# A fused decoder layer on eight cores: work moved between the queues of a scan loop, and a shorter path for its last two steps

## The chip, the cores and the metric

The kernel runs on all 8 cores of one Trainium2 chip. The metric is device time in microseconds of the slowest core. One profiled execution, on its slowest core, gives the rows below. Engines: PE is TensorE, PEld its weight loads, DVE VectorE, ACT ScalarE, POOL GpSimd, SP the queue that issues DMAs.

## The reference

One decoder layer with three parts, each followed by a layer norm, over 4 sequences of 256 tokens with 256 features:

```
x = layernorm(x + mamba(x))            # Win, conv of 4 taps, silu, dt = softplus, scan over 16 states, gate, Wout
x = layernorm(x + x @ attention)       # attention = softmax(q k^T) of ctx, q = ctx Wq + bq, k = ctx Wk + bk
x = layernorm(x + ffn(x))              # activations rounded to 8 bits, weights to -1, 0, 1 times mean |w|
# the scan:   h = exp(A dt_t) * h + dt_t * B_t * hs_t ;  y_t = sum over n of h[n] * C_t[n]
# the gate:   y = (y + hs * D) * silu(gate)
```

## The kernel before, in words

Each core computes 128 tokens (M), with the 128 before them as a prefix of the scan (T = 256). Channels stand in partitions: 512 of them are 4 chunks of 128. The scan has 32 steps; a step is one chunk and a pair of the 16 states, 128 x 512 (two states, 256 tokens each). The step's work goes over four engines:

- ScalarE: `decays` (L734), two exponentials, into a ring of 12.
- TensorE: `input_terms` (L448), two fp32 products of the transposed u (u = dt * hs) with diagonals of B, into one of 4 PSUM banks. For the last pair of each chunk (steps 7, 15, 23, 31) GpSimd makes the terms instead (L883, tile ub), from rows of B that come by DMA into Bb.
- VectorE: `scan_states` (L1037), one scan, into a ring of 8.
- GpSimd: `apply_c` (L886), h times C into hc; for step 31 VectorE does it (`last_apply_c`, L1066).
- TensorE: `sum_y` (L476), two transposing products that add hc to the y of the chunk in PSUM. It lags 4 steps.

The order of every queue is written out by hand: each engine runs its own loop over SLOTS = 0 to 35. In slot s TensorE makes the input of step s and sums step s - 4, ScalarE makes the decays of step s, GpSimd applies C to step s, and VectorE scans step s - 1. All other work is hung into these slots by the tables PE_AT, ACT_AT, POOL_AT and DVE_AT: the gate (product in slot 3, tanh in 5, `gate_silu` in 6), q and k and their attention (`query_key`, `read_qk`, `energy`, `exp_energy`, `att_transpose`, `wout_G`), the means of |w1| and |w2| (`abs_w1`, `abs_w2`, `sum_weights` with four products each, `weight_mean`), the rounding of both weights, and for each chunk `apply_gate` (z = y * g2), `z_transpose`, `read_z` and `add_z`. All queues run in order. An engine waits only by semaphores; every PSUM bank has a list of uses (BANK_USES), and a use waits for the reader of the use before it.

After the loop: last z transposed, times Wout into two accumulators (`acc_last_z`, L526), the second norm (L1076 to L1085), q in bf16 transposed, two up products, silu, rounding of h, transposes, the down products, the last norm, the store. Two runs of filler products (`fill`, L487) stand in TensorE's queue there. Ahead of the loop: the input projection, the convolution (VectorE for chunks 0 to 2, L957), silu, dt, B and C rows through DRAM to be spread over the partitions.

## Time and profile before

| | us |
|---|---|
| runs of the kernel: median, lowest, highest of 3 | 83.9, 83.16, 83.91 |
| the profiled execution's own time | 82.95 |
| its span on the slowest core (core 3) | 81.2 |
| spans of all cores | 78.3 to 81.2 |

The span runs from the first to the last instruction; 1.75 us lie around it. The loop takes it from about 18 to 62 us. Times in the rows are from the span's start. Granted clock is TensorE's share of its full speed.

### The profile page before, as it was taken

The page shows a single profiled execution, that of the slowest core. Times are in us where ns is not written, and L with a number is a line of the kernel's source. Part 1 is how long each engine was busy: PE and PEld are TensorE (multiplying, and loading weights), DVE is VectorE, ACT ScalarE, POOL GpSimd, SP SyncE. Part 2 cuts the span into 40 slices and gives each one's busy share as a digit, 9 for nine tenths or more (in the row PEclk, how much of TensorE's full clock was granted, in tenths as well). Part 3 has the DMA queues.
Part 4 walks back from the last instruction along what each step waited for, and adds up shares of the span by engine and source line. Part 5 has one row for each costly group of instructions (what it writes and reads, how often), then busy time and mean ns, then how long its engine had stood idle before and what let it go on. Part 6 is the DMA issues. An engine that isn't in the chain of part 4 may idle for free.

```text
span 81.2 us, 1231 instructions; the slowest of 8 cores (78.3 to 81.2 us)
## 1 busy us (share of the span) xinstructions
PE 70.2 (86%) x387; PEld 55.6 (69%) x387; DVE 61.7 (76%) x101; ACT 59.2 (73%) x128; POOL 45.0 (56%) x69
## 2 busy tenths in 40 slices
PE   4999499979998949999999999999999779698700
PEld 4977299858766828899898899988897454243400
DVE  1003584597899999999999999999999629649370
ACT  4247646579999909699999999999992089363630
POOL 3010896049958799646949589996698304000000
PEclk9999999999999999999999999999999999999999
DMA  1767999300999992000000000000000000000001
GB/s 5 237 179 143 297 304 326 145 9 0 88 290 274 379 384 85 0 4 0 0 0 4 8 0 0 0 0 0 0 0 0 0 8 0 0 0 0 0 0 65
DMA packets 3210, 6.56 MB, mean 81 GB/s; under 512 B 498, under 2 KB 1924, under 8 KB 2948
## 3 DMA queue, kind: packets, MB, share of 16 engines
q1 hardware_dynamic: 3060, 6.35, 27.0%
q10 hardware_dynamic: 144, 0.13, 0.5%
q8 instruction: 3, 0.05, 0.2%
q14 instruction: 3, 0.02, 0.1%
HBM read 6.34 MB, written 0.14 MB: 80 GB/s over the span
## 4 chain that ended last, share of the span: by engine, by line
ACT 33%; DMA 21%; PE 17%; DVE 15%; issue 5%; SPq 4%; POOL 2%; DVEq 0%; ACTq 0%
ACT decay L734 17%; DMA Bb<-b_rows 11%; DMA win<-in_win 8%; DVE h L1050 4%; ACT w2f L712 3%; ACT w1q L721 3%; SPq L279 3%; ACT w1f L712 2%; PE bank L351 2%; PE bank L463 2%; PE bank L361 2%; DMA c_rows<-bc_rows 2%; PE bank L483 2%; DVE hmax L1101 2%; POOL ub L883 2%
## 5 line engine op out<-in xcount | busy, mean ns | idle before, releaser
L1050 DVE TENSOR_TENSOR_SCAN h<-decay,bank 128x512 f32<-128x512 f32 x28 | 32.5, 1202 | 0.9 <-PE bank L463 0.7
L895 POOL TENSOR_TENSOR hc<-h,Cb 128x256 f32<-128x256 f32 x31 | 25.2, 826 | 7.8 <-DVE h L1050 6.6
L463 PE MATMUL bank<-diag_B,uT 128*128 128x256 f32 x112 | 28.6, 382 | 0.5 <-DVE uT L1016 0.5
L734 ACT ACTIVATE decay<-dt,negA 128x255 f32<-128x255 f32 x64 | 27.8, 501 | 0.0
L463 PEld LDWEIGHTS bank<-diag_B,uT 128*128 128x128 f32 x112 | 19.5, 190 | 2.5 <-DVE uT L1016 0.8
L483 PE MATMUL bank<-ident,hc 128*128 128x128 f32 x64 | 12.1, 277 | 1.7 <-POOL hc L895 1.5
L483 PEld LDWEIGHTS bank<-ident,hc 128*128 128x128 f32 x64 | 8.3, 141 | 4.8 <-POOL hc L895 2.3
L869 POOL TENSOR_TENSOR diag_B<-ident,bc 128x512 f32<-128x512 f32 x6 | 6.2, 1056 | 3.8 <-DVE diag_B L994 3.8
L492 PE MATMUL bank<-w1q,identb 128*128 128x512 bf16 x27 | 6.2, 379 | 0.0
L1050 DVE TENSOR_TENSOR_SCAN h<-decay,ub 128x512 f32<-128x512 f32 x4 | 5.9, 1482 | 0.0
L333 PE MATMUL bank<-xT,win 128*128 128x256 f32 x16 | 4.8, 450 | 1.2 <-DMA win<-in_win 1.1
L883 POOL TENSOR_TENSOR ub<-u,Bb 128x512 f32<-128x512 f32 x4 | 5.1, 1274 | 0.6 <-DMA Bb<-b_rows 0.6
L957 DVE SCALAR_TENSOR_TENSOR conv<-bank,vec,conv 128x255 f32<-128x255 f32 (+2 forms) x9 | 4.3, 481 | 1.3 <-ACT conv L641 0.9
L333 PEld LDWEIGHTS bank<-xT,win 128*128 128x128 f32 x16 | 3.3, 226 | 2.6 <-DMA win<-in_win 1.8
L320 PE MATMUL bank<-ones 128*128 128x128 f32 x16 | 3.8, 431 | 1.2 <-DVE ones L949 1.2
L492 PEld LDWEIGHTS bank<-w1q,identb 128*128 128x128 bf16 x27 | 2.6, 98 | 3.1
L320 PEld LDWEIGHTS bank<-ones 128*128 128x128 f32 x16 | 3.5, 330 | 1.2 <-DVE ones L949 1.2
L703 ACT ACTIVATE w2q<-w2f 128x512 bf16<-128x512 f32 x4 | 2.5, 620 | 1.9 <-DMA w2f<-in_w 1.9
L740 ACT ACTIVATE zT<-bank 128x128 f32<-128x128 f32 x4 | 1.1, 272 | 3.3 <-PE bank L512 3.3
L951 DVE TENSOR_SCALAR negA<-negA 128x64 f32<-128x64 f32 x1 | 0.2, 196 | 4.3 <-ACT negA L772 4.3
L911 POOL TENSOR_TENSOR std<-vareps,phalf 128x1 f32<-128x1 f32 x1 | 0.6, 568 | 4.5 <-DVE vareps L1082 4.5
L712 ACT ACTIVATE w2f<-w2f,winv 128x512 f32<-128x512 f32 x4 | 2.9, 729 | 0.0
(136 smaller groups left out, 110.7 us busy)
## 6 DMA issues: line engine op xcount, KB each, us to landing
w1f<-in_w SPq DMA_DIRECT2D x1, 1024.0 KB, 10.0
w2f<-in_w SPq DMA_DIRECT2D x1, 1024.0 KB, 11.1
Cb<-c_rows SPq DMA_DIRECT2D x1, 768.0 KB, 7.6
wing<-in_wing SPq DMA_DIRECT2D x1, 512.0 KB, 10.8
win<-in_win SPq DMA_DIRECT2D x3, 128.0 KB, 5.0
...
```

Of the source, the lines that this page charges most:

```text
L320: nc.tensor.matmul(bank("bc")[:, 0:P], ones[:, 0:P], ones[:, 0:P], start=True, stop=True)
L333: mm = nc.tensor.matmul(bank(name)[:, 0:T], win[:, c, k, :], xT[:, k, :], start=(k == 0), stop=(k == HK - 1))
L463: mm = nc.tensor.matmul(inputs(step).rearrange("p (j t) -> p j t", j=2)[:, :, half * M:(half + 1) * M], uT[:, c, half, :], diag_B[:, half, ...
L483: mm = nc.tensor.matmul(bank(f"y{c}")[:, 0:P], hc[:, step % HC_RING, j, :], ident[:, :], is_transpose=True, start=False, stop=(n + j == N ...
L492: nc.tensor.matmul(bank("q2T1"), identb[:, :], w1q[:, 0, 0:512], start=True, stop=True)
L712: nc.scalar.activation(w, w, ACT.Copy, scale=winv[:, which:which + 1], bias=ROUND).then_inc(wscaled_ready[which], 1)
L734: a = nc.scalar.activation(decay[:, step % DECAY_RING, j, 1:T], dt[:, c, 1:T], ACT.Exp, scale=negA[:, i:i + 1])
L869: nc.gpsimd.tensor_tensor(diag_B[:, :, n, :], ident[:, :].unsqueeze(1).unsqueeze(1).to_broadcast([P, 2, 2, P]), bc[:, :, n].unsqueeze(3).t ...
L883: nc.gpsimd.tensor_tensor(ub[:, turn % 2, :, :], u[:, c, :].unsqueeze(1).to_broadcast([P, 2, T]), Bb[:, POOL_PAIRS.index(n // 2), :, :], A ...
L895: nc.gpsimd.tensor_tensor(hc[:, step % HC_RING, :, :], h[:, step % H_RING, :, M:T], Cb[:, n:n + 2, :], ALU.mult).then_inc(hc_ready, 1)
L957: return nc.vector.scalar_tensor_tensor(out=conv[:, c, j:T], in0=bank(f"proj{c}")[:, 0:T - j], scalar=vec[:, V_CONV + c * K + K - 1 - j:V_ ...
L1050: nc.vector.tensor_tensor_scan(h[:, step % H_RING, :, :].rearrange("p j t -> p (j t)"), decay[:, step % DECAY_RING, :, :].rearrange("p j t ...
```

## The change

- The q and k reads with their bias (`read_qk`) go from VectorE's slot 9 to ScalarE's slot 9; the q/k product goes from TensorE's slot 8 to 7.
- The fourth piece of |w1| goes from VectorE's slot 1 to ScalarE's slot 6; the |w2| pieces go from ScalarE's slots 9, 10, 12, 13 to 12, 13, 14, 17.
- The four partial sums of |w| are added by GpSimd (two small additions, slots 9 and 19), and TensorE takes one product instead of four; that of w2 goes from slot 15 to 20, its mean on VectorE from 16 to 21.
- The gate's product goes ahead of the loop, its tanh to slot 4 and its silu to 5.
- The load of the identity goes behind those of win, wx, wbc and wdt; the bf16 identity is made after the convolution.
- z(0), z(1), z(2) go from VectorE's slots 12, 20, 27 to 11, 19, 26; z(3) goes from behind the loop to slot 31, for the steps up to 29. Transposes and add_z move with the tables below.
- g2 of the last chunk is transposed (slot 17), halved, and multiplied into the rows of C of the last two pairs (`gated_rows`, GpSimd slot 18). Steps 30 and 31 take these rows, their two states are added on GpSimd (late0) and VectorE (late1), and go into acc without y: late0 through the PSUM of zT3 by an identity product, late1 as a factor of Wout of its own.
- In the tail q and h are transposed in fp32 straight after the rounding addition; the subtraction and the clamp are done by the read from PSUM, into bf16 (q on VectorE instead of ScalarE; h's second half by ScalarE with a bias and no clamp).

The core of the diff:

```
--- before.py
+++ after.py
@@ -65,7 +65,7 @@
-    ["dt2", "uT1", "qk", "wsum1", "wsum2", "zT0", "attT", "zT1", "zT2", "wg", "zT3", "qT", "down"],
+    ["dt2", "uT1", "qk", "wsum1", "zT0", "g2T", "wsum2", "attT", "zT1", "zT2", "wg", "zT3", "qT", "down"],
@@ -81,18 +81,19 @@
-PE_AT = {"vG": STEPS + 1, "v": STEPS + 2, "gate": 3, "uT": {3: 1, 10: 2}, "qk": 8, "wsum1": 11, "energy": 12, "zT": {18: 0, 25: 1, 28: 2},
-         "wsum2": 15, "add_z": {21: 0, 27: 1, 30: 2}, "attT": 22, "wg": 31}
-ACT_AT = {"gate": 5, "uT": {4: 1, 11: 2}, "zT": {19: 0, 26: 1, 29: 2}, "ex": 17, "attT": 24,
-          "w2_abs": {9: 0, 10: 1, 12: 2, 13: 3}, "scale": ({15: 0, 16: 1, 18: 2, 20: 3}, {24: 0, 25: 1, 27: 2, 28: 3}),
+PE_AT = {"g2T": 17, "vG": STEPS + 1, "v": STEPS + 2, "uT": {3: 1, 10: 2}, "qk": 7, "wsum1": 11, "energy": 12, "zT": {14: 0, 26: 1, 29: 2},
+         "wsum2": 20, "add_z": {17: 0, 28: 1, 30: 2}, "attT": 24, "wg": 31}
+ACT_AT = {"g2T": 18, "gate": 4, "uT": {4: 1, 11: 2}, "zT": {15: 0, 27: 1, 30: 2}, "ex": 17, "attT": 25, "qk": 9, "w1_abs": 6,
+          "w2_abs": {12: 0, 13: 1, 14: 2, 17: 3}, "scale": ({15: 0, 16: 1, 18: 2, 20: 3}, {24: 0, 25: 1, 27: 2, 28: 3}),
...
-POOL_AT = {"ssum": 18}
-DVE_AT = {"u": {7: 2, 8: 3}, "w1_abs": {1: 3}, "g2": 6, "qk": 9, "w1_mean": 12, "energy": 13, "z": {12: 0, 20: 1, 27: 2},
-          "ssum": 17, "w2_mean": 16, "vT": STEPS - 1}
-POOL_LEAD = 3
+POOL_AT = {"ub": {4: 7, 12: 15, 20: 23, 25: 31}, "Cg": 18, "wsum": {9: 0, 19: 1}, "ssum": 18}
+DVE_AT = {"u": {7: 2, 8: 3}, "g2": 5, "w1_mean": 12, "energy": 13, "z": {11: 0, 19: 1, 26: 2, 31: 3},
+          "ssum": 17, "w2_mean": 21, "vT": STEPS - 1}
...
+LATE = 2
@@ -281,12 +284,12 @@
-            load("ident", ident[:, :], ident_d)
...
+            load("ident", ident[:, :], ident_d)
@@ -435,15 +438,13 @@
             def sum_weights(i):
...
-                name, lo, hi = f"wsum{i + 1}", i * PIECES, (i + 1) * PIECES
-                pe.wait_ge(wabs_ready[i], PIECES)
+                name, lo = f"wsum{i + 1}", i * PIECES
+                pe.wait_ge(wrow_ready, i + 1)
...
-                for at in range(lo, hi):
-                    mm = nc.tensor.matmul(bank(name)[:, 0:1], mean_of[:, :], wsum[:, at:at + 1], start=(at == lo),
-                                          stop=(at == hi - 1))
-                mm.then_inc(full(name), 1)
+                nc.tensor.matmul(bank(name)[:, 0:1], mean_of[:, :], wsum[:, lo:lo + 1], start=True,
+                                 stop=True).then_inc(full(name), 1)
...
             def input_terms(step):
@@ -475,13 +476,11 @@
             def sum_y(step):
...
-                if step < STEPS - 1:
-                    pe.wait_ge(hc_ready, step + 1)
-                else:
-                    pe.wait_ge(last_hc_ready, 1)
+                pe.wait_ge(hc_ready, step + 1)
+                last = N - 1 if step < STEPS - PAIRS else N - 1 - 2 * LATE
...
-                                          is_transpose=True, start=False, stop=(n + j == N - 1), skip_group_check=True)
+                                          is_transpose=True, start=False, stop=(n + j == last), skip_group_check=True)
...
             def fill(task):
@@ -510,6 +509,21 @@
+            def gate_transpose():
...
+                wait_free(pe, "g2T")
+                nc.tensor.transpose(bank("g2T")[:, 0:M], g2[:, DI - P:DI], ident[:, :]).then_inc(full("g2T"), 1)
...
+            def last_z_transpose():
...
+                pe.wait_ge(late_ready[0], 1)
+                wait_free(pe, f"zT{DC - 1}")
+                nc.tensor.matmul(bank(f"zT{DC - 1}")[:, 0:P], ident[:, :], late[:, 0, :], start=True, stop=False,
+                                 skip_group_check=True)
+                wait_read(pe, f"y{DC - 1}")
+                nc.tensor.matmul(bank(f"zT{DC - 1}")[:, 0:P], z[:, DC - 1, :], ident[:, :], is_transpose=True, start=False,
+                                 stop=True, skip_group_check=True).then_inc(full(f"zT{DC - 1}"), 1)
...
             def add_z(c):
...
-                    nc.tensor.matmul(bank(f"acc{a}")[:, 0:H], zT[:, DC - 1, :], wout2[:, a, :], start=False, stop=True,
+                    nc.tensor.matmul(bank(f"acc{a}")[:, 0:H], zT[:, DC - 1, :], wout2[:, a, :], start=False, stop=False,
+                                     skip_group_check=True)
+                pe.wait_ge(late_ready[1], 1)
+                for a in (1, 0):
+                    nc.tensor.matmul(bank(f"acc{a}")[:, 0:H], late[:, 1, :], wout2[:, a, :], start=False, stop=True,
...
             def q_transpose():
...
-                out = bank("qT").bitcast(BF16)
...
-                    mm = nc.tensor.transpose(out[:, k * M:(k + 1) * M], qb[:, k * P:(k + 1) * P], identb[:, :])
+                    mm = nc.tensor.transpose(bank("qT")[:, k * M:(k + 1) * M], qv[:, k * P:(k + 1) * P], ident[:, :])
...
+            gate()
...
-                if 0 <= s - LAG_Y < STEPS:
+                if 0 <= s - LAG_Y < STEPS - LATE:
...
+                    last_z_transpose()
...
-                if s == PE_AT["gate"]:
-                    gate()
...
+                act.wait_ge(ld["w1"], 16)
+                at = PIECES - 1
+                nc.scalar.activation(w1q[:, :, :].rearrange("p k f -> p (k f)")[:, piece(w1f, at)], w1f[:, piece(w1f, at)],
+                                     ACT.Abs, accum_out=wsum[:, at:at + 1]).then_inc(wabs_ready[0], 1)
...
             def abs_w2(i):
@@ -892,8 +932,31 @@
-                nc.gpsimd.tensor_tensor(hc[:, step % HC_RING, :, :], h[:, step % H_RING, :, M:T], Cb[:, n:n + 2, :],
+                if step == STEPS - LATE:
+                    pool.wait_ge(Cg_ready, 1)
+                    factor = Cg[:, 0:2, :]
+                else:
+                    factor = Cb[:, n:n + 2, :]
+                nc.gpsimd.tensor_tensor(hc[:, step % HC_RING, :, :], h[:, step % H_RING, :, M:T], factor,
...
+                if step == STEPS - LATE:
+                    pool.wait_ge(hc_ready, step + 1)
+                    nc.gpsimd.tensor_tensor(late[:, 0, :], hc[:, step % HC_RING, 0, :], hc[:, step % HC_RING, 1, :],
+                                            ALU.add).then_inc(late_ready[0], 1)
...
+            def gated_rows():
...
+                wait_read(pool, "g2T")
+                nc.gpsimd.tensor_tensor(Cg[:, :, :], Cb[:, N - 2 * LATE:N, :],
+                                        g2T[:, :].unsqueeze(1).to_broadcast([P, 2 * LATE, M]), ALU.mult).then_inc(Cg_ready, 1)
...
+            def add_partial_sums(i):
...
+                pool.wait_ge(wabs_ready[i], PIECES)
+                lo = i * PIECES
+                link(nc.gpsimd.tensor_tensor(wsum[:, lo:lo + 2], wsum[:, lo:lo + 2], wsum[:, lo + 2:lo + 4], ALU.add))
+                nc.gpsimd.tensor_tensor(wsum[:, lo:lo + 1], wsum[:, lo:lo + 1], wsum[:, lo + 1:lo + 2],
+                                        ALU.add).then_inc(wrow_ready, 1)
...
             def sum_diagonals():
...
+                if s in POOL_AT["ub"]:
+                    input_terms(POOL_AT["ub"][s])
...
+                if s in POOL_AT["wsum"]:
+                    add_partial_sums(POOL_AT["wsum"][s])
+                if s == POOL_AT["Cg"]:
+                    gated_rows()
@@ -1052,11 +1113,15 @@
             def apply_gate(c):
-                dve.wait_ge(y_summed, PAIRS * (c + 1))
+                dve.wait_ge(y_summed, PAIRS * (c + 1) - (LATE if c == DC - 1 else 0))
...
-                nc.vector.tensor_tensor(z[:, c, :], bank(f"y{c}")[:, 0:P], g2[:, c * P:(c + 1) * P],
-                                        ALU.mult).then_inc(read(f"y{c}"), 1)
+                if c < DC - 1:
+                    a = nc.vector.tensor_tensor(z[:, c, :], bank(f"y{c}")[:, 0:P], g2[:, c * P:(c + 1) * P], ALU.mult)
+                else:
+                    a = nc.vector.scalar_tensor_tensor(out=z[:, c, :], in0=bank(f"y{c}")[:, 0:P], scalar=0.5,
+                                                       in1=g2[:, c * P:(c + 1) * P], op0=ALU.mult, op1=ALU.mult)
+                a.then_inc(read(f"y{c}"), 1)
...
             def read_vT():
@@ -1067,9 +1132,12 @@
-                n = chunk(STEPS - 1)[1]
-                nc.vector.tensor_tensor(hc[:, (STEPS - 1) % HC_RING, :, :], h[:, (STEPS - 1) % H_RING, :, M:T], Cb[:, n:n + 2, :],
+                dve.wait_ge(Cg_ready, 1)
+                slot = (STEPS - 1) % HC_RING
+                nc.vector.tensor_tensor(hc[:, slot, :, :], h[:, (STEPS - 1) % H_RING, :, M:T], Cg[:, 2:4, :],
...
+                dve.wait_ge(last_hc_ready, 1)
+                nc.vector.tensor_tensor(late[:, 1, :], hc[:, slot, 0, :], hc[:, slot, 1, :], ALU.add).then_inc(late_ready[1], 1)
...
             def second_norm():
@@ -1089,11 +1157,13 @@
-                link(nc.vector.tensor_scalar(qv[:, :], xc[:, :], qscale[:, 0:1], ROUND, ALU.mult, ALU.add))
-                nc.vector.tensor_scalar(qb[:, :], qv[:, :], ROUND, 127.0, ALU.subtract, ALU.min).then_inc(q_ready, 1)
+                nc.vector.tensor_scalar(qv[:, :], xc[:, :], qscale[:, 0:1], ROUND, ALU.mult, ALU.add).then_inc(q_ready, 1)
...
             def read_q2():
...
-                nc.vector.tensor_copy(q2T[:, 0:FK // 2, :].rearrange("p k l -> p (k l)"),
-                                      bank("q2T0").bitcast(BF16)[:, 0:FK // 2 * M]).then_inc(read("q2T0"), 1)
+                nc.vector.tensor_scalar(q2T[:, 0:FK // 2, :].rearrange("p k l -> p (k l)"), bank("q2T0"), ROUND, 127.0,
```

## Rows read from the trace of the kernel before

**Rows 1.** Page: busy by engine. Stretch: its length, busy PE, PEld, DVE, ACT, POOL; clock.

```profile
PE 70.2 (86%) x387; PEld 55.6 (69%) x387; DVE 61.7 (76%) x101; ACT 59.2 (73%) x128; POOL 45.0 (56%) x69
...
46.00:62.00 16.00, 16.00 (x102) 14.03 (x100) 15.87 (x18) 15.37 (x37) 13.51 (x18) 1.00 0.00 0
```

**Rows 2.** Who waited for whom: us in total, times, longest.

```profile
POOL hc L895 <- DVE h L1050: 6.6, 13, 1.2
...
DVE h L1050 <- PE bank L463: 0.7, 1, 0.7
```

**Rows 3.** The page's costliest groups: busy, mean ns, idle before.

```profile
L1050 DVE TENSOR_TENSOR_SCAN h<-decay,bank 128x512 f32<-128x512 f32 x28 | 32.5, 1202 | 0.9 <-PE bank L463 0.7
L895 POOL TENSOR_TENSOR hc<-h,Cb 128x256 f32<-128x256 f32 x31 | 25.2, 826 | 7.8 <-DVE h L1050 6.6
...
L869 POOL TENSOR_TENSOR diag_B<-ident,bc 128x512 f32<-128x512 f32 x6 | 6.2, 1056 | 3.8 <-DVE diag_B L994 3.8
...
L883 POOL TENSOR_TENSOR ub<-u,Bb 128x512 f32<-128x512 f32 x4 | 5.1, 1274 | 0.6 <-DMA Bb<-b_rows 0.6
```

**Rows 4.** Timeline ahead of the loop: start, us, instruction, idle before and its releaser.

```profile
2.08 0.43 SPq L279 DMA_DIRECT2D ident<-in_ident  x1
...
9.83 1.13 PE L333 MATMUL bank<-xT,win 128*128 128x256 f32 x4 [1.12 <-DMA win<-in_win]
...
13.15 0.42 ACT L650 ACTIVATE hs<-conv 128x256 f32<-128x256 f32 x1 [0.63 <-DVE conv L957]
```

**Rows 5.** Timeline of the loop's first third, two waits.

```profile
30.09 0.44 PE L483 MATMUL bank<-ident,hc 128*128 128x128 f32 x2 [1.22 <-POOL hc L895]
...
34.04 0.59 ACT L676 COPY uT<-bank 128x512 f32<-128x512 f32 x1 [0.62 <-PE bank L411]
```

**Rows 6.** Timeline of VectorE in the loop.

```profile
21.64 0.66 DVE L1006 TENSOR_REDUCE wsum<-w1f 128x1 f32<-128x512 f32 x1
...
33.84 0.45 DVE L999 TENSOR_SCALAR qk<-bank,vec 128x256 f32<-128x256 f32 x1
...
34.61 3.43 DVE L1050 TENSOR_TENSOR_SCAN h<-decay,bank 128x512 f32<-128x512 f32 x3
...
48.67 3.43 DVE L1050 TENSOR_TENSOR_SCAN h<-decay,bank 128x512 f32<-128x512 f32 x3
...
53.28 3.51 DVE L1050 TENSOR_TENSOR_SCAN h<-decay,bank 128x512 f32<-128x512 f32 x3
```

**Rows 7.** Timeline of TensorE and GpSimd, slots 18 to 27.

```profile
47.02 1.03 PE L463 MATMUL bank<-diag_B,uT 128*128 128x256 f32 x4
...
48.10 0.61 PE L521 MATMUL bank<-zT,woutT 128*128 128x128 f32 x4
48.25 0.71 POOL L901 TENSOR_SCALAR diag_srec<-ident,srec 128x128 f32<-128x128 f32 x2
...
48.93 0.73 POOL L895 TENSOR_TENSOR hc<-h,Cb 128x256 f32<-128x256 f32 x1
...
55.42 0.38 PE L483 MATMUL bank<-ident,hc 128*128 128x128 f32 x2
```

**Rows 8.** Timeline of the loop's end, all engines.

```profile
61.75 0.72 POOL L895 TENSOR_TENSOR hc<-h,Cb 128x256 f32<-128x256 f32 x1 [0.24 <-DVE h L1050]
61.90 1.65 DVE L1050 TENSOR_TENSOR_SCAN h<-decay,ub 128x512 f32<-128x512 f32 x1
...
62.56 0.98 POOL L907 TENSOR_SCALAR wback<-wmean 128x1 f32<-128x1 f32 x1
...
66.38 0.43 DVE L1076 BATCH_NORM_STATS2 stats<-bank 128x6 f32<-128x256 f32 x1 [1.55 <-PE bank L531]
```

**Rows 9.** Timeline of the tail.

```profile
66.61 3.19 PE L492 MATMUL bank<-w1q,identb 128*128 128x512 bf16 x14
...
69.63 0.29 DVE L1093 TENSOR_SCALAR qb<-qv 128x256 bf16<-128x256 f32 x1
...
74.44 0.76 DVE L1118 TENSOR_SCALAR q<-hv 128x512 bf16<-128x512 f32 x2
```

More of the change, by code:

```diff
@@ L170, in decoder_layer @@
         z = sb("z", [P, DC, P])
+        g2T = sb("g2T", [P, M])
+        Cg = sb("Cg", [P, 4, M])
+        late = sb("late", [P, 2, M])
         zT = sb("zT", [P, DC, M])
@@ L551, in q2_transpose @@
             def q2_transpose(half):
-                pe.wait_ge(q2_ready, half + 1)
-                out = bank(f"q2T{half}").bitcast(BF16)
+                pe.wait_ge(hv_ready[half], 1)
                 for k in range(FK // 2):
-                    mm = nc.tensor.transpose(out[:, k * M:(k + 1) * M], q2[:, half, k * P:(k + 1) * P], identb[:, :])
+                    mm = nc.tensor.transpose(bank(f"q2T{half}")[:, k * M:(k + 1) * M], hv[:, half, k * P:(k + 1) * P],
+                                             ident[:, :])
                 mm.then_inc(full(f"q2T{half}"), 1)
@@ L613, in _ @@
                     z_transpose(PE_AT["zT"][s])
+                if s == PE_AT["g2T"]:
+                    gate_transpose()
                 if s in PE_AT["add_z"]:
                     add_z(PE_AT["add_z"][s])
-            z_transpose(DC - 1)
             acc_last_z()
@@ L681, in read_bcT, with read_qk @@
                 nc.scalar.copy(bc_rows[:, :], bank("bcT")[0:BC_ROWS, 0:T]).then_inc(read("bcT"), 1)
+            def read_qk():
+                wait_full(act, "qk")
+                nc.scalar.activation(qk[:, 0, :], bank("qk")[:, 0:H], ACT.Identity, bias=vec[:, V_BQ:V_BQ + 1])
+                nc.scalar.activation(qk[:, 1, :], bank("qk")[:, H:2 * H], ACT.Identity,
+                                     bias=vec[:, V_BK:V_BK + 1]).then_inc(read("qk"), 1)
             def exp_energy():
@@ L740, in read_z @@
                 nc.scalar.mul(zT[:, c, :], bank(f"zT{c}")[:, 0:P], 0.5).then_inc(read(f"zT{c}"), 1)
-            def read_q():
-                wait_full(act, "qT")
-                nc.scalar.copy(qT[:, :, :].rearrange("p k l -> p (k l)"),
-                               bank("qT").bitcast(BF16)[:, 0:HK * M]).then_inc(read("qT"), 1)
             def up_silu(half):
@@ L798, in _ @@
                     read_att()
+                if s == ACT_AT["qk"]:
+                    read_qk()
+                if s == ACT_AT["w1_abs"]:
+                    abs_w1()
                 if s in ACT_AT["w2_abs"]:
@@ L805, in _ @@
                         sign_weights(which, ACT_AT["sign"][which][s])
+                if s == ACT_AT["g2T"]:
+                    read_gT()
                 if s in ACT_AT["zT"]:
@@ L812, in _ @@
                 sign_weights(1, i)
-            read_q()
             for half in range(2):
@@ L995, in first_B_diagonals @@
                 a.then_inc(diag_low_ready, 1)
-            def read_qk():
-                wait_full(dve, "qk")
-                nc.vector.tensor_scalar(qk[:, 0, :], bank("qk")[:, 0:H], vec[:, V_BQ:V_BQ + 1], None, ALU.add)
-                nc.vector.tensor_scalar(qk[:, 1, :], bank("qk")[:, H:2 * H], vec[:, V_BK:V_BK + 1], None,
-                                        ALU.add).then_inc(read("qk"), 1)
             def abs_w1(i):
@@ L1096, in quantize_x @@
                                         ALU.mult).then_inc(scale_ready, 1)
+                wait_full(dve, "qT")
+                nc.vector.tensor_scalar(qT[:, :, :].rearrange("p k l -> p (k l)"), bank("qT")[:, 0:HK * M], ROUND, 127.0,
+                                        ALU.subtract, ALU.min).then_inc(read("qT"), 1)
                 nc.vector.tensor_scalar(x2[:, :], xc[:, :], rstd[:, 0:1], EPS / 127.0, ALU.mult, ALU.mult)
@@ L1137, in _ @@
             constants()
-            dve.wait_ge(ld["ident"], 16)
-            nc.vector.tensor_copy(identb[:, :], ident[:, :])
             earlier_taps(0)
@@ L1142, in _ @@
             earlier_taps(2)
+            dve.wait_ge(ld["ident"], 16)
+            nc.vector.tensor_copy(identb[:, :], ident[:, :])
             read_xdt()
@@ L1182, in _ @@
             scales_of_h()
-            for half in range(2):
-                quantize_h(half)
+            quantize_h(0)
             read_q2()
```

42 lines of the change are left out of this document (19 added, 23 removed).

## The prediction

> **What bounds the kernel now.** I read the busy shares first: no engine stands out [rows 1], and over 46 to 62 us, the second half of the loop, TensorE is busy 16.00 of 16 us, VectorE 15.87, ScalarE 15.37. The waits come next: a scan on VectorE waited for a product 0.7 us in all, once, while GpSimd waited 6.6 us for scans [rows 2]. So the 32 scans set the pace, TensorE has nothing to spare behind them, and GpSimd has room. The costs come from the groups [rows 3]: a scan lasts 1.20 us and the next starts 1.12 after it (three in a row take 3.43, [rows 6]); a GpSimd product by C starts 0.07 after its scan's end and takes 0.72; GpSimd on 128x512 takes 1.06 (both operands broadcast) or 1.27.
>
> What matters most is how far apart the queues stand in the same slot. In slot s VectorE scans step s-1, GpSimd applies C to step s, so it waits for a scan of VectorE's slot s+1, and TensorE makes the input of step s and sums step s-4. TensorE began the input of step 21 at 47.0, GpSimd finished its slot 18 at 48.93 [rows 7], and VectorE scanned step 21 at 48.67 + 1.12 = 49.8 [rows 6]. TensorE is two to three slots ahead, and VectorE lives on that lead.
>
> **Before the loop.** The load of win2 released its product at 9.83 [rows 4]. Without the identity ahead of it, it lands up to 0.45 us earlier (that issue takes 0.43). VectorE's own chain to the last silu at 13.15 [rows 4] gives only 0.1 of that, TensorE's queue behind the silu some 0.35. I take -0.3, between 0 and -0.45. The gate's four products (some 0.45 each) fall between the u transpose and the first input, where TensorE now idles and then runs ahead of a first scan that waits for ScalarE; they cost nothing, at worst 0.2.
>
> **The first half of the loop.** VectorE loses a |w1| piece (0.6) and the two q/k reads (33.84 to 34.61, 0.77) [rows 6], and the w2 mean moves behind step 20 (0.36). ScalarE gains these: 0.6 for |w1| and 0.8 for q and k. Its waits change: TensorE stood until 30.09 for GpSimd's product, itself late by the load of Bb, and ScalarE stood until 34.04 for the u transpose behind it [rows 5]. The q/k product moves ahead of that wait, so this transpose comes 0.87 + 0.3 earlier, and ScalarE, free at about 31, waits there 1.7 instead of 0.6. Behind it ScalarE has two more |w2| pieces and the read of g2T (1.4 together): its last decay comes where it came before, within 0.2. So ScalarE alone would keep the loop's end where it is, whatever VectorE saves. Scan 18 started at 46.2 (two scans and a z(1) of 0.2 before the one at 48.67), and now starts at 46.2 - 0.3 - 0.6 - 0.77 - 0.36, plus some 0.3 of small waits for products: 44.5.
>
> **Where it is lost: wsum2 in slots 19 and 20.** TensorE's product of w2's mean now stands in slot 20 and waits for two additions that GpSimd does at the end of its slot 19. GpSimd: scan 18 ends at 45.7; product 18 until 46.5; gated rows of C (1.06 to 1.27, I take 1.15, it resembles both rows) until 47.6; the two diagonals of slot 18, 0.71 [rows 7], until 48.3; product 19 until 49.0; two tiny additions, each bounded by 0.1 and by the 0.72 of a whole product, I take 0.25 each, until 49.55. TensorE is at that point of slot 20 at about 46.6, so it stands for 3 us; queued behind are the input of step 21 and all later ones. One product (0.2), the input (0.9): scan 21 starts at 50.65, not at 49.8. VectorE's w2 mean in slot 21 waits inside the same hole.
>
> Then the second change of place bites. z(2) stands in VectorE's slot 26, ahead of scan 26, and needs the sum of step 23, which TensorE does in slot 27. Before, input 21 to that sum took 47.02 to 55.80, 8.8, with an add_z of 0.43 inside that now stands in slot 17 [rows 7]: 8.35 now, all TensorE's own work. So the sum ends at 49.75 + 8.35 = 58.1, z(2) takes 0.2, and scan 26 starts at 58.3; before it was the third of the scans from 53.28, at 55.55 [rows 6], and VectorE needed z(2) only one scan later. From scan 26 to the end of scan 30 it took 6.1 before (until 61.65, a read of vT ahead of scan 31 at 61.90, [rows 8]), with z(2) and some waits for decays in it; now 4 x 1.12 + 1.2 = 5.7. End of scan 30: 64.0, that is +2.35. With the cheapest additions and gated rows it is +1.9, with the dearest +3.2.
>
> **The last two pairs.** Before: scan 30's end at 61.65 to the statistics at 66.38 [rows 8], 4.73. Now step 30 is summed by GpSimd (a second instruction), then goes over TensorE and ScalarE as zT3, and four more products go into acc. The row to read is scan 31: 1.65 instead of 1.20, because GpSimd's product from 61.75 to 62.47 ran beside it, and then wback, one column, took 0.98 until that scan ended [rows 8]. A scan with both inputs in SBUF and a GpSimd instruction take turns. So: product 30 until +0.79 after scan 30; scan 31 until +2.0; only then the addition of late0, until +2.35; ident and z products and ScalarE's read until +3.15; four products for zT3 until +4.1; late1, ready at about +3.15 (hc 0.42, an addition 0.3), has two more for acc1 until +4.8. That is +0.1, where the change shortens the path only if late0 gets in first: then 3.9, a gain of 0.8. The Trainium skill, "SBUF — State Buffer", section "SBUF: two separate sides", calls the pair of ports that VectorE and GpSimd share an exclusive lock for a whole instruction, which speaks against this part of the change; by that rule, which the two stretched rows bear out, it is the 4.8, without it the 3.9.
>
> **The tail.** One VectorE instruction goes from each quantization (0.3 for q, 0.38 for h, [rows 9]), the fp32 transposes and the clamping reads from PSUM are longer by 0.15 and 0.2 each, and q's transpose can't start before the fill that ends 3.19 after it began [rows 9]. I take -0.2 in all, between 0 and -0.5.
>
> **The sum.** Profiled execution 82.95; +2.35 (the head's -0.3 is in it), +0.1, -0.2: +2.25, 85.2. The median of the runs shown is 83.9, 0.95 above that execution; I carry the difference over: 86.1.
>
> **Rivals.**
> A. The hold at wsum2 costs nothing, for TensorE's lead covers it or GpSimd is much earlier. For: VectorE had no idle time before and saves 1.7. Against: the 47.0 and 48.93 above. Then ScalarE's decays set the end: -0.1 with the head, +0.1, -0.2: 83.7.
> B. As A, and late0 gets in ahead of scan 31 (-0.8), or ScalarE's u read comes earlier too (up to -1). For: the DMA of Bb may land earlier. 82.6.
> C. TensorE's clock falls after standing 3 us in slot 20: every product behind it takes up to twice as long for a while, and all of them are on the path. A slot of 1.09 becomes 2.2; three slots of that are +3 more: 89. Against: the granted clock was 1.00 in the stretch shown [rows 1], but no gap of that length is in it. The Trainium skill, "TensorE: Matmul & The Clock Gate", section "HAM oscillation — how this bites in real kernels", says that an idle TensorE falls back to half rate, which would make it C; nothing in this trace shows it.
> D. The hold is there but z(2) isn't late, for the input ring lets TensorE catch up: scan 21 +0.85, of which VectorE's shorter list gives back little: 84.8. Against: the four instructions of an input go 0.22 apart and the two of a sum 0.11 [rows 7], so a slot of TensorE takes 1.09, against 1.12 of a scan: it catches up nothing.
>
> **How the numbers follow.** A measurement here tells about 1% (0.84 us) from no change. My forecast has 0.50, D 0.10, C 0.08, A 0.15, B 0.17. Slower by over 1%: the forecast, C, and half of D, 0.63. Within 1%: A and the rest of D, 0.20. Faster: B, 0.17. The forecast's own range, from the bounds of the additions, gated rows, head and tail, is 85.2 to 87.3. The range reaches into B at the low end and leaves out C: 82.8 to 87.6.
>
> **What would show it.** Right: TensorE idle some 3 us before the w2 mean's product, released by GpSimd's addition; VectorE waiting once there and once at z(2), over 1 us each; scan 31 and late0's addition one after the other; ScalarE waiting about 1.7 at the second u transpose. Wrong: no idle time on TensorE around 46 to 50 us, scan 26 near 55.5, or late0's addition beside scan 31. If ScalarE's decays end most of VectorE's waits instead, it is A.

## The result and the profile after

The changed kernel took 89.92 us (median of 4 runs, 89.40 to 90.35) beside 83.58 for the kernel before (4 runs, 83.16 to 83.91): a ratio of 1.076, 95% interval 1.067 to 1.085. It is slower, as forecast, but by 7.6% where the forecast said 2.6%, and 89.92 lies above the range of 82.8 to 87.6. Every kernel here also has slow executions, in which some cores show a lower granted clock and the time is some per cent longer; the ratios compare fast executions alone.

The page of the profiled execution (90.12 us; its slowest core is now core 1), the span, TensorE's busy tenths and the clock granted to it in 40 slices of 2.2 us:

```profile
span 88.3 us, 1220 instructions; the slowest of 8 cores (85.5 to 88.3 us)
...
PE   4989899999787987999597089999999789979800
...
PEclk9999999999999999999999955599999999999999
```

The 22nd to 24th digits of TensorE's row (7, 0, 8) show a gap behind 48 us; the clock's digits fall to 5 for three slices, from the 24th (51 us) on. In [rows 1] TensorE was busy in 16.00 of 16 us behind 46 and the clock was 1.00. Windows over the same place, after (length, busy PE, PEld, DVE, ACT, POOL, then the granted clock):

```profile
46.00:48.00 2.00, 2.00 (x13) 1.65 (x11) 1.83 (x3) 2.00 (x6) 0.75 (x2) 1.00 0.03 8
48.00:51.00 3.00, 0.09 (x1) 0.00 (x0) 1.97 (x2) 3.00 (x8) 2.92 (x7) 0.96 0.00 0
51.00:53.00 2.00, 1.93 (x6) 1.66 (x7) 0.32 (x2) 2.00 (x6) 1.93 (x3) 0.50 0.00 0
53.00:56.00 3.00, 3.00 (x11) 2.34 (x10) 1.48 (x2) 2.30 (x6) 0.73 (x1) 0.50 0.00 0
```

TensorE stands for 3 us while GpSimd is busy for 2.92 of them, and then works at 0.50, which is 1.2 of 2.4 GHz. The waits of after name who held whom (us in total, times, longest):

```profile
DVE h L1111 <- PE bank L464: 4.4, 4, 1.6
...
PE bank L446 <- POOL wsum L958: 3.7, 2, 3.0
...
DVE z L1120 <- PE bank L482: 1.3, 1, 1.3
...
DVE h L1111 <- ACT decay L765: 0.9, 2, 0.8
```

VectorE's scans, which waited 0.7 for products before [rows 2], wait 4.4. The timeline of after, all engines, from scan 18 to scan 26 (start, us, instruction, in brackets the idle time before it and its releaser):

```profile
45.95 1.22 DVE L1111 TENSOR_TENSOR_SCAN h<-decay,bank 128x512 f32<-128x512 f32 x1 [0.76 <-ACT decay L765]
...
47.94 1.27 POOL L950 TENSOR_TENSOR Cg<-Cb,g2T 128x512 f32<-128x512 f32 x1
...
50.83 0.19 POOL L958 TENSOR_TENSOR wsum<-wsum 128x1 f32<-128x1 f32 x1
...
51.08 0.58 PE L446 MATMUL bank<-wsum,mean_of 128*128 128x1 f32 x2 [2.99 <-POOL wsum L958]
...
51.52 2.05 PE L464 MATMUL bank<-diag_B,uT 128*128 128x256 f32 x4
...
53.67 1.22 DVE L1111 TENSOR_TENSOR_SCAN h<-decay,bank 128x512 f32<-128x512 f32 x1 [1.61 <-PE bank L464]
...
62.95 0.29 DVE L1120 TENSOR_TENSOR z<-bank,g 128x128 f32<-128x128 f32 x1 [1.27 <-PE bank L482]
...
63.16 5.66 DVE L1111 TENSOR_TENSOR_SCAN h<-decay,bank 128x512 f32<-128x512 f32 x5
```

The hold is where the prediction put it: the mean's product waits for GpSimd's second addition, which comes behind scan 18, product 18, gated rows (1.27), two diagonals, product 19 and the first addition. From scan 18's end at 47.17 to the addition's end at 51.02 is 3.85, and the prediction's list has 3.85 (45.7 to 49.55). But the four products of input 21 then take 2.05 instead of 1.03 [rows 7], and scan 26, the first of the five from 63.16, comes 4.9 us behind the forecast's 58.3. The five scans end at 68.8. The end of the loop, after:

```profile
68.89 0.72 POOL L940 TENSOR_TENSOR hc<-h,Cg 128x256 f32<-128x256 f32 x1 [0.38 <-DVE h L1111]
...
69.25 1.45 DVE L1111 TENSOR_TENSOR_SCAN h<-decay,ub 128x512 f32<-128x512 f32 x1
69.69 1.25 POOL L944 TENSOR_TENSOR late<-hc 128x128 f32<-128x128 f32 x1
...
73.61 0.43 DVE L1144 BATCH_NORM_STATS2 stats<-bank 128x6 f32<-128x256 f32 x1 [2.06 <-PE bank L549]
```

Taken apart between the two profiled executions: the end of scan 30 moves from 61.65 to 68.8 (+7.15), from there to the statistics it is 4.81 and was 4.73 [rows 8] (+0.08), the rest of the span 14.69 and was 14.82 (-0.13), and what lies around the span 1.82 and was 1.75. Sum +7.17, which is 90.12 less 82.95.

**The same stretch on all cores.** The slots of z(0), z(1), z(2) and z(3) cut the time of VectorE into pieces that, in all rows but those of e12, e9 and e10, every core repeats within 0.03 us unless its clock falls. This table, worked out from VectorE's timelines (start of one z to the start of the next, then z(3) to the first statistics), is the measure for most of what follows. It has no row for the kernel before, whose z stand in other slots. "fell" is the same piece on the cores whose granted clock was below 1.00 in it.

| kernel | z(0) to z(1) | fell | z(1) to z(2) | fell | z(2) to z(3) | z(3) to stats |
|---|---|---|---|---|---|---|
| after | 11.86 | 13.52 | | 14.35; core 1: 15.86 | 6.09 | 4.57 |
| e2, hold filled | 11.87 | 13.54 | 12.69 | | 6.09 | 4.57 |
| e3, z(2) back | 11.85 | 13.52 | 12.68 | 14.35 | 6.00 | 3.18 |
| e1, mean later | 11.85 | | 11.08 | | 6.09 | 4.57 |
| e6, e1 + late0 on TensorE | 11.85 | | 11.08 | | 6.09 | 3.90 |
| e4, e1 + z(2) back | 11.85 | 13.53 | 11.30 | | 5.83 | 3.18 |
| e5, e4 + w2's \|w\| early | 11.59 | 13.27 | 10.94 | | 5.97 | 3.18 |
| e7, second additions early | 11.85 | 13.53 | 10.66 | | 6.47 | 4.34 |
| e12, all additions early | 10.53 (two cores 11.24) | | 10.66 | | 6.17 to 6.25 (6.48) | 4.41 to 4.49 (4.34) |
| e8, e7 + z(2) + \|w2\| + late0 | 11.59 | 13.26 | 10.95 | | 5.83 | 3.40 |
| e9, e8 with all additions early | 10.55 to 10.62 | | 10.66 to 10.98 | | 5.82 to 6.00 | 3.40 |
| e10, e9 + z(0) later | 10.52 to 10.93 | | 9.92 to 10.44 | | 5.82 to 5.92 | 3.40 |

A fall of the clock cost a core some 1.67 us in either piece (13.52 less 11.85, 14.35 less 12.69), with one exception: core 1 in the profile of after paid 15.86 less 12.69, 3.2. The slowest of eight cores sets the time, so one core with a fall can be enough.

### The profile page after: what moved, and what is told of

It is laid out like the page before. It is cut to its first block, busy times and chain, and to the rows that moved or that the text cites. A ratio compares the mean times of both kernels' runs of the same rounds, so it can differ in the third digit from the quotient of the medians.

```text
span 88.3 us, 1220 instructions; the slowest of 8 cores (85.5 to 88.3 us)
## 1 busy us (share of the span) xinstructions
PE 73.8 (84%) x378; PEld 57.7 (65%) x378; DVE 60.6 (69%) x97; ACT 60.8 (69%) x132; POOL 47.4 (54%) x75
## 4 chain that ended last, share of the span: by engine, by line
PE 37%; DVE 15%; ACT 14%; POOL 12%; issue 9%; DMA 7%; SPq 2%; POOLq 0%; DVEq 0%
DVE h L1111 11%; PE bank L464 9%; ACT decay L765 8%; POOL hc L940 8%; DMA win<-in_win 7%; PE bank L491 7%; PE bank L354 2%; PE bank L482 2%; ACT w2f L743 2%; PE bank L401 2%; SPq L282 2%; PE bank L364 2%; ACT L822 1%; POOL late L944 1%; POOL Cg L950 1%
## 5 line engine op out<-in xcount | busy, mean ns | idle before, releaser
L940 POOL TENSOR_TENSOR hc<-h,Cb 128x256 f32<-128x256 f32 x30 | 24.4, 824 | 13.5 <-DVE h L1111 10.0
L464 PE MATMUL bank<-diag_B,uT 128*128 128x256 f32 x112 | 30.9, 406 | 0.0
L464 PEld LDWEIGHTS bank<-diag_B,uT 128*128 128x128 f32 x112 | 21.2, 206 | 2.6 <-issue 0.5
L446 PE MATMUL bank<-wsum,mean_of 128*128 128x1 f32 x4 | 1.0, 311 | 3.7 <-POOL wsum L958 3.7
L716 ACT COPY G<-bank 128x512 f32<-128x512 f32 x1 | 0.6, 588 | 4.3 <-PE bank L426 4.3
L446 PEld LDWEIGHTS bank<-wsum,mean_of 128*128 128x128 f32 x4 | 0.8, 248 | 4.2 <-POOL wsum L958 4.2
L777 ACT ACTIVATE g<-bank,hscale 128x512 f32<-128x512 f32 x2 | 1.3, 685 | 2.8 <-PE bank L564 2.8
```

The source lines that it names most:

```text
L446: nc.tensor.matmul(bank(name)[:, 0:1], mean_of[:, :], wsum[:, lo:lo + 1], start=True, stop=True).then_inc(full(name), 1)
L464: mm = nc.tensor.matmul(inputs(step).rearrange("p (j t) -> p j t", j=2)[:, :, half * M:(half + 1) * M], uT[:, c, half, :], diag_B[:, half, ...
L940: nc.gpsimd.tensor_tensor(hc[:, step % HC_RING, :, :], h[:, step % H_RING, :, M:T], factor, ALU.mult).then_inc(hc_ready, 1)
```

## The experiments

All are variants of the changed kernel but the one on the head. Slots are those of the tables at the head of the file.

**e1: the w2 mean later.** Its product and VectorE's read of it two slots later, where GpSimd's additions are done, so that nearly nothing is held.

```diff
-"wsum2": 20   +"wsum2": 22        (PE_AT)
-"w2_mean": 21 +"w2_mean": 23      (DVE_AT)
```

> The changed kernel with w2's mean two slots later: product in TensorE's slot 22, mean in VectorE's slot 23. Theory (order of the queues: TensorE stands 3 us in slot 20 for GpSimd's slot 19, its clock falls, and all behind it is on the path): TensorE has two more inputs to make before it comes to the wait, 2.2 us of work, so it stands under 1 us, the granted clock stays at 1.00, and the time falls from 89.9 to 84 (83.3 to 85). Rival 1 (GpSimd and ScalarE simply have too much work in slots 18 to 25): 88 or more, with GpSimd's product of step 20 still near 52. Rival 2 (only z(2) ahead of its scan holds the loop): 89 to 90.

Ratio 1.029 (1.019 to 1.039), 85.49 us: 4.7% of before's time less than after, from two numbers. TensorE's wait there, in e1's timeline:

```profile
51.21 0.38 PE L446 MATMUL bank<-wsum,mean_of 128*128 128x1 f32 x2 [0.81 <-POOL wsum L958]
```

The hold shrinks from 2.99 to 0.81, and the clock is 1.00 on all eight cores between 46 and 58. So hold and clock together are most of the loss. What is left is more than I expected (85.49 lies above my 83.3 to 85): z(2) still waits 1.2, and the table has 11.85 in z(0) to z(1), which this edit leaves alone.

**e2: the hold filled.** The hold stays, but TensorE computes 13 products of ones by ones into an unused half of the bank ahead of the wait: this takes the clock away as a cause and leaves the wait.

```diff
+HOLD_FILL = 13
...
+                wait_free(pe, name)
+                if i == 1:
+                    for _ in range(HOLD_FILL):
+                        nc.tensor.matmul(bank(name)[:, P:2 * P], ones[:, 0:P], ones[:, 0:P], start=True, stop=True)
                 pe.wait_ge(wrow_ready, i + 1)
-                wait_free(pe, name)
```

> The changed kernel with the 3 us hold kept, but filled: 13 fp32 products of ones (0.22 us each, 2.9 us in all) into a free part of the mean's own bank just ahead of the wait for GpSimd's additions. It tells the price of the clock from that of the hold. Theory: the hold ends when it ended before (GpSimd's additions near 51.0), the granted clock stays at 1.00, an input takes 1.03 us instead of 2.05, and the sum that z(2) waits for comes at 51.3 + 8.2 = 59.5 instead of 62.9; 3.0 to 3.4 us less: 86.6 to 87. Rival (what is behind the hold waits for others anyway, so the clock costs nothing): 89.5 to 90.

Timeline of e2 (its lines stand 4 lower in the file), and its windows:

```profile
47.78 3.07 PE L446 MATMUL bank<-ones 128*128 128x128 f32 x26
...
50.92 0.38 PE L450 MATMUL bank<-wsum,mean_of 128*128 128x1 f32 x2
...
59.62 0.29 DVE L1124 TENSOR_TENSOR z<-bank,g 128x128 f32<-128x128 f32 x1 [1.27 <-PE bank L486]
```

```profile
48.00:51.00 3.00, 2.92 (x27) 2.73 (x25) 1.81 (x2) 3.00 (x7) 2.92 (x7) 1.00 0.00 0
51.00:56.00 5.00, 5.00 (x34) 4.55 (x35) 3.95 (x6) 4.14 (x10) 3.74 (x4) 1.00 0.00 0
```

Useless products for 3 us shorten this stretch: the mean's product comes no earlier, but the clock stays at 1.00 on every core, and z(2) comes at 59.62 where after has 62.95. Piece by piece it is 12.69 on all eight cores against 14.35 or 15.86. By the runs the ratio is 1.059 (1.042 to 1.075), from two executions of 86.79 and 87.77 where I expected 86.6 to 87, and the interval is so wide that it overlaps that of after; that the clock is the cause, and its price of 1.67 on seven cores and 3.2 on one, rest on the trace.

**e3: z(2) back to slot 27.** After, with the hold and the clock left in.

```diff
-"z": {11: 0, 19: 1, 26: 2, 31: 3}
+"z": {11: 0, 19: 1, 27: 2, 31: 3}
```

> The changed kernel with z(2) back in VectorE's slot 27, behind scan 26; the hold and the fallen clock stay. Theory: scan 26 no longer waits for the sum of step 23 and starts at 61.7 instead of 63.2, but z(2), its transpose and add_z are then late as before; 0.8 to 1.3 us less: 88.6 to 89.1. Rival (TensorE's own queue sets the pace there, z(2) only shows it): within 0.3 of 89.9.

Ratio 1.059 (1.049 to 1.069): 1.6% less than after, more than I gave it. The table splits it: nothing before z(2), then 6.00 + 3.18 instead of 6.09 + 4.57. Counted to the end of scan 30, one part is 0.8: VectorE scans 26 while it would wait. The other is 0.66: z(3) now waits 0.65 ahead of scan 31, late0's addition gets in first, and the statistics come 4.14 behind scan 30's end instead of 4.80. This kernel also gave the cleanest view of the clock, since it fell on some cores only. VectorE's and TensorE's timelines of cores 6 and 7, in one execution:

```profile
core 6 of [0, 1, 2, 3, 4, 5, 6, 7], span 84.5 us
...
46.22 0.27 DVE L1120 TENSOR_TENSOR z<-bank,g 128x128 f32<-128x128 f32 x1
...
50.20 0.38 PE L446 MATMUL bank<-wsum,mean_of 128*128 128x1 f32 x2 [2.98 <-POOL wsum L958]
50.45 1.72 PE L464 MATMUL bank<-diag_B,uT 128*128 128x256 f32 x4
...
60.58 0.29 DVE L1120 TENSOR_TENSOR z<-bank,g 128x128 f32<-128x128 f32 x1
...
core 7 of [0, 1, 2, 3, 4, 5, 6, 7], span 83.0 us
...
46.47 0.27 DVE L1120 TENSOR_TENSOR z<-bank,g 128x128 f32<-128x128 f32 x1
...
50.44 0.38 PE L446 MATMUL bank<-wsum,mean_of 128*128 128x1 f32 x2 [2.97 <-POOL wsum L958]
50.69 1.11 PE L464 MATMUL bank<-diag_B,uT 128*128 128x256 f32 x4
...
59.14 0.29 DVE L1120 TENSOR_TENSOR z<-bank,g 128x128 f32<-128x128 f32 x1
```

Both cores hold for the same time, on core 6 the products then slow down and on core 7 they don't: z(1) to z(2) is 14.36 there and 12.67 here.

**e4: both back.** e1 and e3 together.

> Both of it: w2's mean two slots later and z(2) behind scan 26. Theory: with the hold under 1 us, TensorE has its lead again, z(2) is not waited for in either place, and ScalarE's decays and the small waits for products set the end: 83.0 to 84.3, and within 0.4 of the run with the mean alone. If z(2) costs something of its own, this one is over 0.8 faster than that run. Rival (other parts of the change cost 2 us or more): 86 or more.

Ratio 1.015 (1.004 to 1.025), 84.56 us, just above my 83.0 to 84.3. By the ratios it is 1.4% below e1, with intervals that touch; the table has 20.31 from z(1) to the statistics instead of 21.74 on every core, so z(2) does cost by itself, which I had doubted. The end of its loop:

```profile
63.82 0.73 POOL L940 TENSOR_TENSOR hc<-h,Cg 128x256 f32<-128x256 f32 x1 [0.39 <-DVE h L1111]
...
64.60 0.29 DVE L1122 SCALAR_TENSOR_TENSOR z<-bank,g 128x128 f32<-128x128 f32 x1 [0.55 <-PE bank L482]
64.63 0.46 POOL L944 TENSOR_TENSOR late<-hc 128x128 f32<-128x128 f32 x1
...
64.81 1.36 DVE L1111 TENSOR_TENSOR_SCAN h<-decay,ub 128x512 f32<-128x512 f32 x1
...
67.78 0.43 DVE L1144 BATCH_NORM_STATS2 stats<-bank 128x6 f32<-128x256 f32 x1 [0.82 <-PE bank L549]
```

z(3) waits 0.55, scan 31 starts behind the addition and not ahead of it, the addition takes 0.46 instead of 1.25, and the statistics come 4.03 after scan 30's end at 63.75. Those are the two cases of the prediction, 4.8 and 3.9: after has the one (4.8), e4 nearly the other.

**e5: |w2| early.** e4 with ScalarE's four |w2| pieces back in the slots of before.

```diff
-"w2_abs": {12: 0, 13: 1, 14: 2, 17: 3}
+"w2_abs": {9: 0, 10: 1, 12: 2, 13: 3}
```

> Against the run with both put back (84.56): the |w2| pieces back in ScalarE's slots 9, 10, 12, 13 instead of 12, 13, 14, 17. Theory (what is left is ScalarE: it stands 1.9 us for the second u transpose in slot 11, with the |w2| pieces behind that wait, and VectorE then waits 1.3 us for decays from step 18 on): two pieces of 0.62 move into the wait, step 18's decays come about 1.2 earlier, VectorE's waits for decays go, and 0.7 to 1.2 us come off: 83.4 to 83.9. Rival (TensorE's products set the loop after the hold is gone, ScalarE only keeps level): within 0.3 of 84.56, with new waits of VectorE for products.

Ratio 1.019 (1.006 to 1.031), no gain by the runs, where I expected 0.7 to 1.2 us. The table has one all the same: 0.26 + 0.36 - 0.14, about 0.5 us on each core. In the profiled execution it was paid back by a clock that fell on cores 0 and 2 in z(0) to z(1), and core 0 was the slowest. Whether that is so in every run is open.

**e6: late0's sum on TensorE.** e1, and GpSimd's addition left out: step 30's two states are added up by two products with the identity.

```diff
-                pe.wait_ge(late_ready[0], 1)
+                pe.wait_ge(hc_ready, STEPS - LATE + 1)
                 wait_free(pe, f"zT{DC - 1}")
-                nc.tensor.matmul(bank(f"zT{DC - 1}")[:, 0:P], ident[:, :], late[:, 0, :], start=True, stop=False, ...)
+                for j in range(2):
+                    nc.tensor.matmul(bank(f"zT{DC - 1}")[:, 0:P], ident[:, :], hc[:, (STEPS - LATE) % HC_RING, j, :],
+                                     start=(j == 0), stop=False, ...)
```

> Against the run with w2's mean later alone (85.49): late0 is no longer added by GpSimd; TensorE adds step 30's two states by two identity products into the same PSUM. Theory (GpSimd's addition waits for scan 31, since both read SBUF through one pair of ports; there it took 1.25 us instead of 0.46 and the statistics came 4.8 us after scan 30): the statistics come 3.7 to 3.9 after scan 30, 84.4 to 84.8. Rival (late1's way, scan 31, product, addition and the last two products, is as long by itself): within 0.3 of 85.49.

Ratio 1.022 (1.013 to 1.031) beside e1's 1.029, which the intervals don't tell apart. The piece from z(3) to the statistics falls from 4.57 to 3.90, on all cores: the addition behind scan 31 costs 0.67. The 3.18 of e3 and e4 can't be set beside this, since their z(3) starts 0.85 to 0.97 behind scan 30's end and not 0.23. Counted from that end it is 4.13 here, 4.14 in e3 and 4.03 in e4: TensorE's way and GpSimd's addition ahead of the scan are worth nearly the same.

**e7: the second additions earlier.** After, with GpSimd's additions for w2 in slot 17 instead of 19 and TensorE's product left in slot 20.

```diff
-"wsum": {9: 0, 19: 1}
+"wsum": {9: 0, 17: 1}
```

> The changed kernel with one number changed: GpSimd's two additions for w2's mean stand in its slot 17 instead of 19, ahead of the gated rows and the diagonals. TensorE's product stays in slot 20 and VectorE's mean in 21. Theory (it is the distance between the two places that costs, not the place of the product): GpSimd's slot 17 is done near 46.7, TensorE comes to the product near 48, so there is no hold and no fallen clock; z(2) is still waited for some 1.0 us: 85.0 to 85.8, as with the product two slots later. Rival (the additions in slot 17 wait for ScalarE's last |w2| piece, also in slot 17, and hold GpSimd's products): 87 or more.

Ratio 1.037 (1.027 to 1.046): one number gives back half of the loss. z(1) to z(2) is 10.66 instead of 12.69 (the hold) or 14.35 (hold and clock), so the hold by itself is worth 2.0 there. The one wait for additions left, in the waits of e7:

```profile
PE bank L446 <- POOL wsum L958: 1.7, 1, 1.7
```

That is the mean of w1 in slot 11, waiting for the additions of slot 9. The slowest core in e7, core 1 (84.4 us), is the one on which the clock fell behind it.

**e8: all together.** e7, with z(2) of e3, |w2| of e5 and late0 of e6.

> All repairs at once: the additions in GpSimd's slot 17, z(2) behind scan 26, the |w2| pieces back in slots 9 to 13, step 30's states added by TensorE. Theory: no hold, VectorE waits for almost nothing from step 8 on, the head is 0.3 earlier and the end after scan 30 is 0.9 shorter than before: 82.3 to 83.2, 1 to 2% faster than the kernel before (83.6 to 84.2). Rival (VectorE's list is shorter by 1.3 us, but TensorE at 1.09 us a slot and the load of Bb set the end): 83.6 to 84.2, the same as before.

Ratio 1.017 (1.008 to 1.025), short of the 1 to 2% faster than before that I expected. Timeline and windows of its slowest core, core 5:

```profile
33.69 0.38 PE L446 MATMUL bank<-wsum,mean_of 128*128 128x1 f32 x2 [1.71 <-POOL wsum L955]
```

```profile
34.00:38.00 4.00, 4.00 (x15) 3.45 (x15) 2.63 (x5) 2.87 (x8) 2.97 (x4) 0.62 0.01 2
```

The first hold, 1.71 us, is left, and behind it the clock of this core falls to 0.62 over four microseconds: 13.26 instead of 11.59. A second term was too large as well: from scan 30's end to the statistics it is 4.26 and was 4.72 before, so the end is 0.46 shorter and not the 0.9 that I expected. Both are part of why the sum of the parts missed.

**e12: all additions earlier, and nothing else.** The test of that reading on the changed kernel.

```diff
-"wsum": {9: 0, 19: 1}
+"wsum": {7: 0, 17: 1}
```

> The changed kernel with two numbers changed: GpSimd's additions in its slots 7 and 17 instead of 9 and 19; z(2), the |w2| pieces, the transposes and the addition of late0 stay as the change has them. Theory (the two holds are nearly all of the loss; the rest, z(2), ScalarE's order and late0 behind scan 31, is some 1.5 to 2.5 us): ratio to before 1.015 to 1.030, against 1.076 of the change and 1.037 with the second pair of additions alone. Rival (the hold in slot 11 costs nothing, since the next wait takes its place): 1.035 or more.

Ratio 1.020 (1.014 to 1.026), within the expected 1.015 to 1.030; e7, which differs from it by the first pair alone, had 1.037. z(0) to z(1) falls from 11.86 to 10.53 on six cores and 11.24 on two, and the clock is 1.00 on all cores. Timeline of core 7:

```profile
20.20 5.67 DVE L1111 TENSOR_TENSOR_SCAN h<-decay,bank 128x512 f32<-128x512 f32 x5 [0.73 <-PE bank L464]
...
33.59 0.28 PE L446 MATMUL bank<-wsum,mean_of 128*128 128x1 f32 x2
...
43.52 2.31 DVE L1111 TENSOR_TENSOR_SCAN h<-decay,bank 128x512 f32<-128x512 f32 x2
```

The mean's product no longer waits. The last two scans are 17 and 18, so scan 18 starts 1.12 behind 43.52, 24.4 behind the first scan. So the first pair in slot 9 cost 0.6 to 1.3 us by itself, and 1.67 more where the clock fell.

**e9: e8 with all additions early.**

> Against the run with all repairs (ratio to before 1.017): GpSimd's additions for w1's mean in its slot 7 instead of 9; nothing else. Theory (the same fault once more, smaller: TensorE stands 1.7 us in slot 11 for GpSimd's slot 9, and on some cores its clock falls after it; the lead that is lost there shows as waits of VectorE for the energy product and for step 13's input, 1.5 us together): the wait in slot 11 goes, ScalarE's 3.5 us at the first zT shrink to about 1.5, and 0.8 to 1.3 us come off: ratio 1.000 to 1.007. Rival (add_z in slot 17 waits for ScalarE's exponentials anyway, so TensorE loses what it gains): ratio 1.013 or more.

Ratio 0.998 (0.994 to 1.002), the time of before and a little under the 1.000 to 1.007 that I expected. With z(2), |w2| and late0 put right as well it is 2.2% below e12.

**e10: z(0) later.** e9, with what surrounds the softmax moved apart: z(0)'s transpose, its reading by ScalarE and its products two to three slots later, gate's transpose one, the gated rows two.

```diff
-PE_AT  "g2T": 17, "zT": {14: 0, ...}, "add_z": {17: 0, ...}
+PE_AT  "g2T": 18, "zT": {16: 0, ...}, "add_z": {19: 0, ...}
-ACT_AT "g2T": 18, "zT": {15: 0, ...}     POOL_AT "Cg": 18
+ACT_AT "g2T": 19, "zT": {18: 0, ...}     POOL_AT "Cg": 20
```

> As the run before this one, and z(0)'s transpose, its read and add_z at 16, 18 and 19 instead of 14, 15 and 17, with g2's transpose, read and the gated rows at 18, 19 and 20. Theory (TensorE stands 1.0 us in slot 17, for add_z's bank is freed by ScalarE's exponentials of slot 17, and ScalarE stands at zT in slot 15): both go; with the head 0.3 earlier and the end 0.8 shorter the ratio to before is 0.985 to 0.995. Rival (VectorE is busy throughout from there, or GpSimd's later gated rows are late): the same as the run before this one within 0.3%.

Ratio 0.988 (0.980 to 0.997), as expected: well below the change, and below the kernel before by 1.2% with an interval that ends just short of 1. In e8 ScalarE waited 3.5 for z(0)'s transpose; here it doesn't wait for it, while TensorE still waits 1.2 for ScalarE's reading of it. z(1) to z(2) is 9.92 to 10.44 instead of e9's 10.66 to 10.98; which of the moves does it, the run doesn't tell. Window of e10:

```profile
46.00:62.00 16.00, 16.00 (x104) 14.36 (x104) 14.92 (x17) 14.91 (x37) 14.09 (x18) 1.00 0.00 0
```

TensorE is busy for all of the second half again, as in [rows 1]. e4 and e8, whose z(3) waits the same 0.55, have 3.18 and 3.40 in the last column, so e10 may have some 0.2 us to gain with late0's addition on GpSimd; that wasn't run.

**e11: the head alone.** The kernel before, with the identity's load behind those of the projections and its bf16 copy behind VectorE's taps.

```diff
-            load("ident", ident[:, :], ident_d)      (first)
+            load("ident", ident[:, :], ident_d)      (behind "wdt")
-            nc.vector.tensor_copy(identb[:, :], ident[:, :])      (ahead of earlier_taps(0))
+            nc.vector.tensor_copy(identb[:, :], ident[:, :])      (behind earlier_taps(2))
```

> The kernel before with one part of the change: the identity loaded behind wdt, and the bf16 identity made behind the convolution. Theory: everything from the last silu on is 0.3 us earlier (the store of the C rows at 16.28 instead of 16.58), and nothing takes it back: ratio 0.995 to 0.998. Rival (the load of Bb, which lands behind the other loads, sets step 7 and gives nothing back): 0.999 to 1.001.

Ratio 0.999 (0.994 to 1.004), an interval that holds both the expected gain and the rival of none. The first scan comes 0.25 earlier on the mean of the cores (19.66 after 19.91), but on the profiled core ScalarE waits 3.0 instead of 1.9 for the load of w2, and the span's mean over the cores is 80.0 against 79.9.

## Why the prediction was right about the hold and wrong about what stands before and behind it

**Before the loop: not shown.** -0.3 forecast, and -0.3 between the two slowest cores (first scan 20.20 after 20.50). But that agreement is luck: over all eight cores the first scan comes at 19.98 on the mean in after and at 19.91 before, and the cores of before alone lie between 18.93 and 20.50. e11 has 19.66, and no gain at the end that its runs can tell.

**The first half of the loop: failed.** Forecast: scan 18 at 44.5. It started at 45.95, that is 25.75 behind the first scan, and before it was as far (46.2 less 20.50): all that VectorE was spared came back as waiting. ScalarE's wait at the second u transpose, told as 1.7, was 1.96. The working had said that ScalarE left no room, and then took VectorE's savings off scan 18 in full. More than that, it didn't price the first pair of additions, where the same thing happens as at w2: TensorE's product of w1's mean stands in slot 11 and waits 0.7 to 1.7 us for GpSimd's slot 9. e12 puts this at 1.3 us on most cores, which is most of the 1.45 that scan 18 was late: without it scan 18 stands 24.4 behind the first scan on core 7, and the forecast was 24.3 (44.5 less 20.2). So the saving was there to be had, and the additions of slot 9 took most of it.

**The hold at wsum2: right in place, releaser and length.** 2.99 against 3, and VectorE waits 1.61 at scan 21 and 1.27 at z(2). It waits for products at scans 22 and 25 as well (0.86 and 1.20), which the working didn't have. What failed is what comes behind it: the working had the products of slot 21 on at full clock, and gave the case in which it falls, C, a chance of 0.08, since no gap of that length was in the trace of before. It fell to 0.50 on all eight cores of the profiled execution. e2 shows it as the cause, with the same wait and no fall, and e3's cores 6 and 7 show the price alone, 1.69 there. Of scan 26's lateness against the forecast, 63.16 less 58.3 or 4.9, 3.2 is the clock, 1.45 the later scan 18, and some 0.2 is spread. C's time of 89 was the nearest of the cases to the 89.92; it missed the late scan 18 as well, and the 0.95 carried over (below) hid part of that. The Trainium skill, "TensorE: Matmul & The Clock Gate", section "HAM oscillation — how this bites in real kernels", has an idle TensorE back at half rate, which makes it C. The trace of after agrees, with 0.50 behind the hold on all cores; three cores of e3, at 1.00 behind the same hold, don't. I weighed the missing row more than the rule, and 0.08 was too little.

**z(2).** Right: it waits 1.27 and VectorE has nothing else to do. Put back alone (e3 against e2, e4 against e1, in the table) it is worth 1.4 to 1.5 us, about half of it by late0's turn, a link between the two that the prediction didn't have.

**The last two pairs.** +0.1 forecast, +0.08 measured, and the order as told: scan 31 (1.45), late0's addition (1.25) behind it, 4.8 from scan 30 to the statistics. The other case, 3.9, is e4's 4.03. The exclusive lock that the prediction took from the Trainium skill, "SBUF — State Buffer", "SBUF: two separate sides", is borne out in the main: the same addition takes 0.46 where scan 31 comes second and 1.25 where it is first. But in after it ends at 70.94, only 0.24 behind the scan's end at 70.70, where a full turn of its own would take 0.46; what it does beside the scan stays open.

**The tail.** -0.2 forecast, -0.13 measured, 14.69 after 14.82 on the two slowest cores.

**Carrying it to the median.** I added 0.95 for the distance of the median from the profiled execution. After's profiled execution lay 0.2 above its median, so this term pointed the wrong way and hid a part of the miss: 85.2 against 90.12 is 4.9, 86.1 against 89.92 is 3.8.
